# Output products of two expert pairs issued together in the first expert stage

**Profiler page.** One profiled execution on the slowest core, in us unless ns is written; L12 is line 12 of the kernel. 1 busy time (PEld: TensorE's weight loads), 2 busy tenths in 40 slices (PEclk: granted clock), 3 DMA queues, 4 the chain that ended last, 5 costly groups with the idle time before them and its releaser, 6 DMA issues. The chain is left out here.

```text
span 3939.9 us, 81269 instructions
## 1 busy us (share of the span) xinstructions
PE 3614.4 (92%) x27552; PEld 1426.3 (36%) x27552; DVE 2554.8 (65%) x4657; ACT 1845.0 (47%) x3213; POOL 1688.2 (43%) x1762
## 2 busy tenths in 40 slices
PE   6999969999999999999999599999699999999998
PEld 3555523333333333333333244444333333333333
DVE  5888857778788878888887366666444444444443
ACT  3555534444444444444444133232366666666665
POOL 4555524444444444444444332332255544455543
PEclk9999989999999999999999799999799999999999
DMA  1111134444444433444443477776333333333332
GB/s 63 56 51 53 48 96 103 103 103 103 103 104 99 97 95 96 97 96 97 99 103 95 89 121 114 117 121 111 71 90 89 89 86 76 75 88 89 89 87 54
DMA packets 244203, 356.38 MB, mean 90 GB/s; under 512 B 131248, under 2 KB 138288, under 8 KB 243376
## 3 DMA queue, kind: packets, MB, share of 16 engines
q1 hardware_dynamic: 239408, 345.65, 39.5%
q10 hardware_dynamic: 4608, 8.39, 0.8%
HBM read 308.09 MB, written 45.83 MB: 90 GB/s over the span
## 5 line engine op out<-in xcount | busy, mean ns | idle before, releaser
L338 POOL TENSOR_TENSOR F_total<-F_total,F_weighted 128x512 f32<-128x512 f32 x640 | 812.5, 1270 | 1408.1 <-DVE F_weighted L554 910.5
L683 PE MATMUL F_h_bank<-F_xs,F_w_hi 128*128 128x512 f16 x3072 | 1173.2, 382 | 3.6 <-ACT F_hidden L395 2.8
L684 PE MATMUL F_h_bank<-F_xs,F_w_lo 128*128 128x512 f16 x3072 | 1166.3, 380 | 0.0
L694 PE MATMUL F_o_bank<-F_hidden,F_w_out 128*64 128x512 f32 x4096 | 1048.2, 611 | 56.9 <-DVE F_hidden L533 56.1
L399 ACT ACTIVATE F_silu<-F_h_bank 128x512 f32<-128x512 f32 x1024 | 611.9, 598 | 923.0 <-PE F_h_bank L684 877.1
L533 DVE TENSOR_TENSOR F_hidden<-F_silu,F_h_bank 128x512 f32<-128x512 f32 x1024 | 694.6, 683 | 315.7 <-ACT F_silu L399 311.4
L395 ACT ACTIVATE F_hidden<-F_h_bank,F_b 128x512 f32<-128x512 f32 x1024 | 644.9, 684 | 318.4 <-PE F_h_bank L684 314.5
L683 PEld LDWEIGHTS F_h_bank<-F_xs,F_w_hi 128*128 128x128 f16 x3072 | 300.5, 98 | 755.9 <-ACT F_silu L399 312.4
L1530 DVE TENSOR_TENSOR C_products<-C_y_bank,C_t 128x512 f32<-128x512 f32 x512 | 318.0, 684 | 222.3 <-PE C_y_bank L1592 222.3
L694 PEld LDWEIGHTS F_o_bank<-F_hidden,F_w_out 128*64 128x64 f32 x4096 | 225.4, 135 | 535.6 <-issue 389.5
L684 PEld LDWEIGHTS F_h_bank<-F_xs,F_w_lo 128*128 128x128 f16 x3072 | 301.4, 98 | 247.4 <-issue 2.4
(11 more groups left out here) (173 smaller groups left out, 3810.2 us busy)
## 6 DMA issues: line engine op xcount, KB each, us to landing
F_gate_bc<-gate_rows SPq DMA_DIRECT2D x768, 256.0 KB, 6.5
C_windows<-padded SPq DMA_DIRECT2D x256, 152.0 KB, 5.6
A_x_cm<-in_x SPq DMA_DIRECT2D x64, 128.0 KB, 2.7
A_x_half<-in_x SPq DMA_DIRECT2D x64, 128.0 KB, 2.6
rows<-A_out SPq DMA_DIRECT2D x32, 256.0 KB, 2.0
F_x_ln<-rows SPq DMA_DIRECT2D x32, 256.0 KB, 11.5
F_x<-rows SPq DMA_DIRECT2D x32, 256.0 KB, 4.5
rows<-F_y SPq DMA_DIRECT2D x32, 256.0 KB, 4.8
```

The source lines that it names most:

```text
L338: nc.gpsimd.tensor_tensor(total[:, c, :], total[:, c, :], weighted[:, k % 2, :], ALU.add).then_inc(added, 1)
L683: nc.tensor.matmul(dst, w_hi[m][:, w:w + 128], cols, start=True, stop=False)
L684: nc.tensor.matmul(dst, w_lo[m][:, w:w + 128], cols, start=False, stop=True).then_inc(h2_ready if m else h1_ready, 1)
L694: last = nc.tensor.matmul(o_bank[64 * e:64 * e + 64, g % 2, :], w_out[:, column(u), :], hidden[:, u % ring, :], start=n < 2, stop=n >= upp ...
```

**Timings so far.**

- time, median of 3 runs: 3945.16 us (3943.01 to 3945.41)
- profiled execution, its own time: 3941.68 us
- its span: 3939.9 us
- granted TensorE clock, mean: 0.982 of full
- TensorE busy (matmul): 3614.4 us, 92%
- VectorE busy: 2554.8 us, 65%
- ScalarE busy: 1845.0 us, 47%
- GpSimd busy: 1688.2 us, 43%
- 1200 to 2000 us (first expert stage): TensorE, VectorE busy: 755.41 us, 639.92 us
- same window: granted clock: 1.00

**Task.**

```python
logits = jnp.einsum('bsd,de->bse', x, gate_w) + gate_b
probs = jax.nn.softmax(logits, axis=-1)
top_probs, top_idx = jax.lax.top_k(probs, 2)
top_probs = top_probs / jnp.sum(top_probs, axis=-1, keepdims=True)
dispatch = jnp.sum(jax.nn.one_hot(top_idx, n_experts, dtype=x.dtype) * top_probs[..., None], axis=-2)
h1 = jnp.einsum('bsd,edh->bseh', x, w1)
h2 = jnp.einsum('bsd,edh->bseh', x, w2)
hidden = jax.nn.silu(h1) * h2
expert_out = jnp.einsum('bseh,eho->bseo', hidden, w3)
return jnp.einsum('bseo,bse->bso', expert_out, dispatch)
```

**Modification.** In the first expert stage two output groups are issued behind units 1, 5, 9, ... (after every four units) in place of one behind every odd unit. VectorE weights both behind the same unit, in place of one behind every even unit. The second expert stage keeps its order. The matmuls, their operands and the buffers stay the same.

```diff
@@ -580,10 +580,14 @@   (VectorE, sample)
                     k = u - (upp + lag + 1)
-                    if k % upp == 0 and k < 0 and not first:
-                        weigh(i - 1, 1 - q, 2 * pairs + k // upp)
-                    if k % upp == 0 and k >= 0 and not tail:
-                        weigh(i, q, k // upp)
+                    those = [k // upp] if gelu and k % upp == 0 else []
+                    if not gelu and u % 4 == 1:
+                        those = [(u - 5) // 2, (u - 3) // 2]
+                    for g in those:
+                        if g < 0 and not first:
+                            weigh(i - 1, 1 - q, 2 * pairs + g)
+                        if g >= 0 and not tail:
+                            weigh(i, q, g)
@@ -720,8 +724,11 @@   (TensorE, sample)
                     k = u - (upp + lag)
-                    if k % upp == 0 and not (first if k < 0 else tail):
+                    if gelu and k % upp == 0 and not (first if k < 0 else tail):
                         outputs(i, k // upp)
+                    if not gelu and k % 4 == 2 and not (first if k < 0 else tail):
+                        for g in (k // 2 - 1, k // 2):
+                            outputs(i, g)
```

**Predicted.** TensorE was taken to bound the first expert stage, VectorE one stretch of each sample. A gain of 2.4 less a loss of about 0.4 nets 2.0 us per sample, 64 us over 32 samples: 3881 us, range 3860 to 3912.

**After the run.** Run time went down by 2.5%.

The changed kernel takes 3846.22 us (median of four runs, 3844.90 to 3847.28) against 3945.19 us before: ratio 0.975, 95% interval 0.9733 to 0.9767. That is 99.0 us, or 2.5%, faster. The forecast was 3881 us with a range of 3860 to 3912: the right direction, but a gain of 64 us where 99 came.

A forecast was written before the change was run, and what follows sets the result against it.

The forecast's parts named there:

- the stretch around the gate steps: Router's end to the gates' transpose, bound by VectorE: forecast to end after 17.9 to 18.3 us, a loss of about 0.4.
- The saving per pair: First expert stage, TensorE: two output groups issued together cost 1.96 instead of 2.22 us, 0.26 saved per pair.
- Outside the stretch around the gate steps: Rest of each sample: eleven single groups (12.2 us) become five pairs (9.8 us), a gain of 2.4 us.
- the norm would be in time: Behind a pair: the layer norm reaches its transpose in time; silu, weightings and adds keep some 0.6 us of slack.
- one weighting fewer: VectorE-bound stretch, ahead of the residual: VectorE does one weighting less, 0.6 us less.
- a wait on the second group: VectorE-bound stretch, unit 17: VectorE idles about 0.4 us for the second group of the pair.
- both weightings stand ahead of the gate steps: VectorE-bound stretch: both weightings of a pair come before gate steps in VectorE's order; no separate size given.
- The way to the other side: Paired weightings delay the gate chain; three pairs cost 1.1 us each, about 3974 us; slower by over 0.2% given 0.04.

**Why the prediction was wrong in size.**

The main cause of the measured outcome is TensorE's order: two output groups are issued back to back. Where VectorE has its new order it is worth about 72 us: with single groups put back and VectorE's new order kept, the kernel took 3918.29 us in place of 3846.22. The forecast had named this cause and the two ways in which it acts. A unit below is one expert for half the tokens, 32 of them per sample, and the stretch around the gate steps runs from the router to the gates' transpose.

First, each time TensorE leaves its f16 matmuls for an f32 output group and comes back, this costs about 0.26 us beyond the matmuls themselves. A plain stretch shows it without any wait: two groups and four units took 5.68 us and take 5.43. Outside the stretch around the gate steps there are five merged pairs a sample, 1.3 us. Second, one group of 1.11 us moves from ahead of the router into the stretch around the gate steps, where TensorE waited 2.8 us a sample for VectorE. With VectorE's new order in both kernels, that stretch took 17.25 us with five single groups and takes 17.42 with six groups in pairs. With a single unit put back between the two groups of every pair, it took 18.37, and the kernel 3923.28 us: the moved group costs so little as half of a pair, and not as a single group.

The rest, about 24 us, comes from VectorE's order, which alone gave 3918.29 against 3942.1 us (the kernel before, run beside it). The two need each other: TensorE's pairs with VectorE's old order gave only 11.8 us, 3930.28 against 3942.1, since VectorE then waits for a group that is issued later.

Point by point:

- **The saving per pair** was put at 0.26 us, read from the second expert stage, where such pairs already stood. Measured: 5.68 against 5.43 us. This step was right.
- **Outside the stretch around the gate steps** (eleven single groups become five pairs) 2.4 us were forecast and 2.71 came, 32.99 to 30.28. Most of the missing 0.3 us is TensorE's wait, 0.25 us, ahead of the layer norm's transpose. The forecast said that the norm would be in time, but left out that it had not quite been so before: TensorE's transpose began 0.47 us after the last f16 start, and begins 0.22 us after it now. The reason is VectorE's order. Before, GpSimd's norm steps stood behind an add (1580.84) whose weighting came only after unit 6 (1580.08), while the row sums that the norm needs were done by 1579.11; with both weightings behind unit 5 GpSimd started the norm 0.7 us after the row sums, in place of 3.0. With VectorE's order alone this wait is gone as well; with TensorE's alone it is 0.36 us. So the forecast left out that VectorE's order would free this wait.
- **The stretch around the gate steps**, which VectorE binds, was forecast to end after 17.9 to 18.3 us in place of 17.7, a loss of about 0.4. It took 17.42, a gain of 0.31. This is the step that failed, and it is worth 0.7 us a sample, 23 of the 35 us missed. The forecast gave two sizes, 0.6 us less for one weighting fewer and 0.4 us more for a wait on the second group; these make 17.5 us. For the 0.4 to 0.8 us above that it named only that both weightings stand ahead of the gate steps, without a price from rows, and they did not come. The pair behind unit 25 did not hold up the end either, because each group has its own wait. The first needs only tiles that are two units older, so it was out at 1545.9 while VectorE still worked on the tiles of the second, and F_y set the end. With the first group made to wait for both, TensorE's wait for F_y was gone, the stretch took 17.81 us and the kernel 3861.93, 15.7 us more. A forecast that starts this pair as a block is thus 0.4 us a sample too high; whether that is where the forecast went wrong, its text does not say, and the other 0.3 us stay open.
- **VectorE's own time in the stretch**, from its first hidden tile to F_y, was 16.32 us and is 16.01. One weighting fewer stands ahead of F_y (0.60 us less, from start to start); two short waits for the pair behind unit 17 are new (0.16 and 0.26 us, together the 0.4 that was foreseen); and the gate steps lost 0.1 us less to GpSimd than before.
- **The way to the other side** (each pair in the stretch costs a whole group) did not come about. What comes nearest is the kernel with TensorE's pairs and VectorE's old order: the weighting of an early group stood 1.00 us and the stretch grew to 18.8 us, and even that was no loss against before (3930.28 against 3942.1 us).

The sum: 0.3 outside the stretch and 0.7 in it on top of the forecast 2.0 make 3.0 us a sample; measured 3.02.

What makes leaving and coming back cost 0.26 us can be narrowed by rows, but no run isolated it. The f32 data type is not enough. These rows of TensorE's timeline after show f32 transposes on the full array (128*128) that follow an f16 start by 0.22 us, the f16 matmuls' own distance, with an f16 matmul again 0.44 us later:

```profile
1523.13 0.38 PE L688 MATMUL F_h_bank<-F_xs,F_w_lo 128*128 128x512 f16 x1
1523.35 0.60 PE L653 MATMUL F_x_bank<-F_identity,F_norm 128*128 128x128 f32 x4
1523.79 0.38 PE L687 MATMUL F_h_bank<-F_xs,F_w_hi 128*128 128x512 f16 x1
```

Ahead of an output group, on half the columns (128*64), the distance is 0.31 us. The Trainium skill, "TensorEngine Tiling (Array Packing)", section Key Properties, says that changing the tiling mode drains TensorE. The trace agrees as to where the gap stands: 0.10 us ahead of each change from 128*128 to 128*64, none ahead of the f32 transposes.

**What to carry to other kernels.**

Where one engine sets the pace and goes back and forth between two kinds of matmul, group each kind, and read the price from a place in the trace where the grouping already exists; here two buffers and a consumer that takes both at once were enough. Ask also which work the new grouping moves into a stretch where the pacing engine waits anyway: here that was over a third of the gain, 1.1 of 3.0 us a sample. Move the consumer with the producer: each part alone gave 12 and 24 us here, both gave 99. When the end of a mixed stretch is forecast, follow every wait separately: the first half of a merged block keeps its own, older condition, and it may run while the second half still waits.

**What the runs showed of the hardware.**

Some steps of VectorE on small tiles in SBUF take four times as long when a GpSimd add is under way, and end with it. Timeline of GpSimd and VectorE before:

```profile
1600.11 1.27 POOL L338 TENSOR_TENSOR F_total<-F_total,F_weighted 128x512 f32<-128x512 f32 x1 [2.20 <-DVE F_weighted L554]
1600.27 1.26 DVE L497 SCALAR_TENSOR_TENSOR F_gate<-F_gate 128x128 f32<-128x128 f32 x1
```

And after, where the same step ran free and another one was hit:

```profile
1534.19 2.69 POOL L338 TENSOR_TENSOR F_total<-F_total,F_weighted 128x512 f32<-128x512 f32 x2 [3.04 <-DVE F_weighted L554]
1535.65 1.38 DVE L491 TENSOR_TENSOR F_gate<-F_gate,F_rank 128x128 f32<-128x128 f32 x1
...
1538.31 0.29 DVE L497 SCALAR_TENSOR_TENSOR F_gate<-F_gate 128x128 f32<-128x128 f32 x1
```

L497 falls from 1.26 to 0.29 us, and L491 rises from 0.29 to 1.38: its end, 1537.03, is 0.15 us after that of GpSimd's adds (1536.88). Two steps of a sample are hit in either kernel (L497 and L517 before, L491 and L512 after; the line numbers of these steps are the same in both), about 2.0 us before and 1.8 after, in the very stretch that VectorE binds. Which step is hit follows from when a weighting lets GpSimd start, so moving the weightings moved this cost too. The Trainium skill, "SBUF — State Buffer", section Who interferes with whom, says that a VectorE instruction with two SBUF inputs contends with a GpSimd instruction that reads SBUF, and that whoever issues first holds the shared port pair for its whole instruction. The trace agrees: L497 and L491 read two tiles in SBUF and end 0.15 us behind the add, while the weightings and hidden products, which take one operand from PSUM, stay at 0.68 to 0.69 us. L512, a TENSOR_SCALAR that reads a single tile, was held until the end of an add too (0.87 us against 0.16).
